# Graph attention on one core: a tile's exponentials in two ScalarE instructions instead of four

## The edit

A tile's 4096 columns are exponentiated by two instructions of 2048 columns, issued at w = 0 and w = 4, in place of four of 1024 columns at w = 0, 2, 4 and 6. The row sums are two partial sums instead of four, and a transpose waits for the half that holds its block. Nothing else moves.

```diff
-        esum = sb("esum", [P, NT, 4])
+        esum = sb("esum", [P, NT, 2])
...
             def probs_columns(layer, t, w):
                 r = NT * layer + t
-                pe.wait_ge(exp_done, 4 * r + w // 2 + 1)
+                pe.wait_ge(exp_done, 2 * r + w // 4 + 1)
                 pe.wait_ge(ev_low, 8 * r + w + 1)
...
-            def exp(layer, t, q):
+            def exp(layer, t, half):
                 r = NT * layer + t
-                if q == 0:
+                if half == 0:
                     act.wait_ge(max_ready, r + 1)
-                part = ring[:, r % FR, q * 2 * CH:(q + 1) * 2 * CH]
+                part = ring[:, r % FR, half * 4 * CH:(half + 1) * 4 * CH]
                 nc.scalar.activation(part, part, ACT.Exp, bias=nmx[:, r % 4:r % 4 + 1],
-                                     accum_out=esum[:, t, q:q + 1]).then_inc(exp_done, 1)
+                                     accum_out=esum[:, t, half:half + 1]).then_inc(exp_done, 1)
...
                 for w in range(8):
-                    if T <= NT and w % 2 == 0:
-                        exp(layer, T - 1, w // 2)
+                    if T <= NT and w % 4 == 0:
+                        exp(layer, T - 1, w // 4)
                     if T < NT - 1 and w == 2:
                         query_high(r + 1)
...
-                for q in range(4):
-                    exp(layer, 0, q)
-                    if q == 1:
+                for half in range(2):
+                    exp(layer, 0, half)
+                    if half == 0:
                         query_high(NT * layer + 2)
```

## The program it belongs to

```python
def _agnn(x, a, beta):
    x_norm = x / jnp.clip(jnp.linalg.norm(x, axis=-1, keepdims=True), EPS, None)
    scores = beta[0] * (x_norm @ x_norm.T)
    scores = jnp.where(a > 0, scores, NEG_INF)
    attn = jax.nn.softmax(scores, axis=-1)
    return attn @ x
h = _leaky(_agnn(h_in, a, beta1))
h = _leaky(_agnn(h, a, beta2))
```

## The kernel as it stood

| | |
|---|---|
| median of 3 runs | 2354.39 us (2353.18 to 2354.51) |
| profiled execution | 2354.83 us, span 2353.1 us |
| TensorE busy over the span | 2296.4 us, 98% |
| VectorE | 2032.6 us, 86% |
| ScalarE | 1597.1 us, 68% |
| exponentials of attention, L1287 | 256 instructions, 294.9 us |
| attention | from about 1341 us to the end |

### Its profile

The page is one execution under the profiler, slowest core; times in us unless marked ns, Lnnn a source line. Parts: engine busy times, 40 slices in busy tenths (PEclk is TensorE's granted clock), DMA queues, the critical chain, the costliest instruction groups (busy, mean ns, idle before and its releaser), DMA issues. The chain is left out here.

```text
span 2353.1 us, 33658 instructions
## 1 busy us (share of the span) xinstructions
PE 2296.4 (98%) x12848; PEld 1967.4 (84%) x12848; DVE 2032.6 (86%) x2713; ACT 1597.1 (68%) x2042; POOL 272.4 (12%) x323
## 2 busy tenths in 40 slices
PE   8999999999999999999999899999999799999997
PEld 5888876888888888888888679999998699999996
DVE  6878998999888888888899988888888689999995
ACT  7777775777777666777777566666667566666664
POOL 0100011111000000000043401111111111111111
PEclk9999999999999999999999999999999899999999
DMA  9999998999999998999999744444444445445440
GB/s 398 393 365 362 387 347 317 361 375 366 390 377 377 349 342 326 359 377 377 366 360 348 282 125 142 147 148 144 144 145 143 129 143 150 147 150 152 148 130 14
DMA packets 108141, 623.73 MB, mean 265 GB/s; under 512 B 12752, under 2 KB 13136, under 8 KB 50640
## 3 DMA queue, kind: packets, MB, share of 16 engines
q1 hardware_dynamic: 103344, 608.22, 71.6%
q0 software_dynamic: 4640, 13.38, 1.7%
HBM read 613.16 MB, written 8.39 MB: 264 GB/s over the span
## 5 line engine op out<-in xcount | busy, mean ns | idle before, releaser
L668 DVE TENSOR_TENSOR low_ring<-raw_ring,high_ring 128x2048 fp32r<-128x2048 f32 x436 | 993.6, 2290 | 145.8 <-ACT high_ring L1132 90.2
L1132 ACT ACTIVATE high_ring<-raw_ring 128x2048 fp32r<-128x2048 f32 x315 | 601.9, 1915 | 203.0 <-PE psum L495 201.4
L490 PE MATMUL psum<-high_ring,xs 128*128 128x512 f32 x1260 | 496.9, 394 | 0.0
L491 PE MATMUL psum<-high_ring,xs 128*128 128x512 f32 x1260 | 490.7, 389 | 0.0
L1292 ACT ACTIVATE pt_h<-psum 128x512 fp32r<-128x512 f32 x512 | 295.5, 597 | 283.6 <-PE psum L602 272.6
L991 DVE TENSOR_TENSOR pt_l<-psum,pt_h 128x512 fp32r<-128x512 f32 x512 | 341.5, 687 | 109.5 <-ACT pt_h L1292 102.9
L590 PE MATMUL psum<-pt_h,xs 128*128 128x256 f32 x2048 | 421.9, 289 | 2.3 <-DVE pt_l L991 2.2
L590 PEld LDWEIGHTS psum<-pt_h,xs 128*128 128x128 f32 x2048 | 334.5, 190 | 12.6 <-DVE pt_l L991 8.0
L495 PE MATMUL psum<-low_ring,xs 128*128 128x512 f32 x1260 | 336.9, 389 | 0.0
L573 PE MATMUL psum<-xs,q_h 128*128 128x512 f32 x1024 | 304.0, 419 | 19.1 <-DVE q_l L969 12.1
L979 DVE CUSTOM_DVE_ANT_0 ring<-psum,ring 128x1024 f32<-128x1024 f32 x256 | 312.3, 1220 | 5.4 <-PE psum L573 5.2
(11 more groups left out here) (155 smaller groups left out, 2040.2 us busy)
## 6 DMA issues: line engine op xcount, KB each, us to landing
raw_ring<-in_adj_t_dram SPq DMA_DIRECT2D x320, 1024.0 KB, 5.3
ring<-in_adj_dram SPq DMA_DIRECT2D x256, 512.0 KB, 3.8
raw_ring<-in_adj_r_dram SPq DMA_DIRECT2D x64, 1024.0 KB, 5.8
raw_ring<-in_adj_dram SPq DMA_DIRECT2D x63, 1024.0 KB, 7.5
x_d<-tmp_r POOLq DMA_DIRECT2D x16, 256.0 KB, 6.3
xr<-x_d POOLq DMA_DIRECT2D x8, 256.0 KB, 8.3
h_d<-hy POOLq DMA_DIRECT2D x16, 128.0 KB, 2.3
x_s<-x_d POOLq DMA_DIRECT2D x16, 128.0 KB, 4.5
```

What stands on the lines that cost most here:

```text
L490: nc.tensor.matmul(o, xs[p % 2][:, 0, u, :], high[:, j, :], start=(u == 0), stop=False)
L491: nc.tensor.matmul(o, xs[p % 2][:, 1, u, :], high[:, j, :], start=False, stop=False)
L668: nc.vector.tensor_tensor(flat(low_tile(T)), raw_tile(T), flat(high_tile(T)).bitcast(fp32), ALU.subtract).then_inc(low_made, 1)
L1132: nc.scalar.activation(flat(high_tile(T)), raw_tile(T), ACT.Copy).then_inc(high_made, 1)
```

## Forecast, written ahead of the run

The prediction took TensorE, without slack, to bound the attention phase; 16.5 us lost in odd steps less about 1 us in filling and draining was given as +15 us, 2369 us, 8 in 10 between 2360 and 2376.

## Timing with the edit

The edit cost 0.68% of the run time.

The kernel became slower: 2370.46 us (2370.38 to 2370.94) against 2354.45 us, ratio 1.0068 with a 95% interval of 1.0055 to 1.0080, or 16.0 us. The profiled spans show the same difference, 2369.2 against 2353.1 us, 16.1 us.

A forecast was written before the change was run, and what follows sets the result against it.

The forecast's parts named there:

- TensorE sets the pace, and what ScalarE saves is worth nothing: Attention phase: TensorE busy 200 of 200 us in layer 0, so ScalarE's savings alone are worth almost nothing.
- The other outcome thought of: Relieved VectorE and ScalarE run ahead, the product finds pt_l ready, only edges gain: 2353 us; within 0.2% given 0.13.
- The longer exponential, put at 0.88 us over the shorter: On ScalarE, one 2048-column exponential takes 0.88 us longer than the 1.16 us of a 1024-column one.
- About 0.6 us for each odd step of layer 0: Layer 0, first product at w = 2: subtraction ends 0.65 us later, so TensorE idles about 0.6 us per odd step.
- The even steps: Even steps have room for the longer exponential, as their products read the probabilities of the step before.
- About 0.5 us for each odd step of layer 1: Layer 1: the weight load already waits 0.32 us on pt_l, so later pt_l costs about 0.5 us per odd step.
- Fifteen odd steps per layer: Odd steps with exponentials, T = 3 to 31, 15 per layer, all lose time: 15 x 0.6 + 15 x 0.5 = 16.5 us.
- A gain of about 1 us in filling and draining: Filling and draining the two layers saves about 1 us, taken off the loss in the odd steps.

## Afterwards

### Why the prediction was right in its cause and total, and wrong in three of its terms

**The main cause.** The change made the kernel 16.0 us slower mainly because in the odd steps ScalarE exponentiates 0.86 us longer ahead of the evictions (1.99 instead of 1.13 us from the start of the exponential to the first eviction), and the first product of that step needs the block which those evictions and VectorE's subtraction deliver. Of the 0.86 us, 0.65 reach TensorE in an odd step of layer 0 and 0.40 in one of layer 1, 13.8 us in 28 such steps. TensorE was busy without a gap there (200.00 of 200 us) and makes none of that up. It is shown by moving only that: with the first exponential of the odd steps behind their first two evictions, and both instructions as long as in the change, the kernel took 2356.99 us instead of 2370.46. With only the first half of a tile's columns split into two instructions again it took 2355.1 us; with only the second half split, 2369.09. With four short instructions, two in a row ahead of the evictions, it took 2381.16 us. So it isn't the length of an instruction as such, but the work queued on ScalarE ahead of what TensorE needs next. The other 2.3 us, outside these steps, are told below.

**TensorE sets the pace, and what ScalarE saves is worth nothing: right.** ScalarE's busy time fell from 1597.1 to 1556.8 us, 40 us, and the kernel became slower. The other outcome thought of, that ScalarE and VectorE so relieved run ahead and the product finds its block ready, didn't come: its matmuls waited for the subtraction 31 times instead of 3. The Trainium skill, "VectorE: DVE Perf Modes", section "The TRN2 errata — SBUF-src ops pay a fixed extra latency per instruction", says that one large operand pays the fixed part once and many small ones pay it each time. This trace agrees: two exponentials of 1024 columns take 2 x 1152 ns, one of 2048 takes 2008, which saves 296 ns. The table in that section of the Trainium skill gives ScalarE 224 cycles of fixed cost from SBUF to SBUF at 1.2 GHz, an estimate of 187 ns; here the measured 296 ns decide. The rule prices the instruction, not its place in the queue.

**The longer exponential, put at 0.88 us over the shorter: right.** By the means of the two pages it is 2008 - 1152 = 856 ns.

**About 0.6 us for each odd step of layer 0: right.** The interval between two tiles' last maxima that holds the odd step grew from 13.85 to 14.50 us, 0.65 at its steady size. Of this, the product's first matmul starts about 0.52 us later relative to the scores ahead of it; from that matmul to the next transposes it is 1.54 us instead of 1.42, as the first weight load no longer hides behind the scores. The even steps didn't change (16.09 us both), as foretold, since their products use blocks of an earlier step.

**About 0.5 us for each odd step of layer 1: too much.** It was 15.71 - 15.31 = 0.40 us. The term rested on a weight load that already waited 0.32 us there for the subtraction; the 0.5 us themselves weren't worked out from rows. What comes later there does count in full, but it comes less late. The subtraction begins 0.63 us behind the start of the first of two evictions where it waits for it (after, 2071.37 and 2072.00), but 1.10 us behind before (2059.24 and 2060.34), since VectorE's masked maximum held it. So 0.47 us of slack took up that much of the 0.86 us, and 0.39 are left. In layer 0 the same gaps were 0.65 and 0.83 us, 0.18 us of slack.

**Fifteen odd steps per layer: one too many.** The intervals between the maxima grow in 14 steps per layer, from tile 5 to tile 31, and not at tile 3 (13.29 and 13.30 us in layer 0). There the maximum holds the subtraction so long that the longer exponential is hidden: it begins 3.01 us behind the maximum of tile 2 in both kernels (1375.87 behind 1372.86, and 1376.90 behind 1373.89). In sum the odd steps cost 8.42 + 5.34 = 13.8 us, not the 16.5 that 15 x 0.6 + 15 x 0.5 gave.

**A gain of about 1 us in filling and draining: wrong in sign.** The stretches outside the odd steps lost 2.3 us together (+1.03, -0.09, +1.40). At the end of layer 1 there are no new scores to fill TensorE's time, and transposes and evictions alternate on two PSUM buffers; an exponential between two evictions holds up that exchange, and the products that TensorE has meanwhile cover only part of it. The transposes of step 32 of layer 1, after, wait for VectorE's subtraction (pt_l):

```profile
2327.04 0.63 PE L602 MATMUL psum<-ident,ring 128*128 128x128 f32 x4 [0.43 <-DVE pt_l L991]
...
2330.58 0.63 PE L602 MATMUL psum<-ident,ring 128*128 128x128 f32 x4 [1.05 <-DVE pt_l L991]
...
2337.05 0.63 PE L602 MATMUL psum<-ident,ring 128*128 128x128 f32 x4 [1.67 <-DVE pt_l L991]
```

The first of these waits was there before, too; the other two weren't. In the kernel before, no wait of this step is longer than this one:

```profile
2317.96 0.63 PE L602 MATMUL psum<-ident,ring 128*128 128x128 f32 x4 [0.43 <-DVE pt_l L991]
```

With either half split, the last stretch takes 42.13 or 42.15 us, with neither 43.06, with both 41.66. With four short instructions in two pairs it takes 43.49 us, so here too it isn't the length of an instruction that counts, but how much stands in one place.

The other two stretches mix the change with the clock. In layer 0 TensorE stands idle ahead of the scores of step 2, waiting for the query (3.84 us before and 3.82 after), and behind that wait its granted clock, of two levels, 1.2 and 2.4 GHz, isn't the same in every trace. In the six traces and two layers the stretch from tile 1 to tile 2 took 14.75 to 15.11 us where the mean granted clock was 0.88 or 0.89 of the full one, and 15.47 to 15.77 us where it was 0.78. The kernel before shows both, 14.75 us in layer 0 and 15.56 in layer 1; the kernel after has them the other way round, 15.77 and 14.98. So the +1.03 us at the start isn't the change's, and the -0.09 us between the layers hides a loss: from tile 31 of layer 0 to tile 0 of layer 1, the drain of layer 0, it took 54.17 us instead of 53.68. The ends thus lost about 0.5 + 1.4 = 1.9 us, and the clock put some 0.4 us on top in these two traces. Why the clock differed wasn't pursued.

So the total, 2369 us foretold and 2370.46 measured, was so close partly by luck, as two errors cancelled: 2.7 us too much for the odd steps, some 2.9 us too little for the ends.

### What to carry to other kernels

Before merging instructions on an engine with idle time, ask what stands behind them in its queue, and when the bounding engine needs that; the shorter busy time bought nothing here, as the work ahead of a needed eviction got longer. If the merged instruction is wanted, put it where the engine idles anyway: moved behind the two evictions that TensorE needed, it cost 2.3 us instead of 16.0. Look at odd and even steps, and at fill and drain, one by one; the same edit was free in the even steps, 0.65 us in the odd ones of one layer and 0.40 in the other's.

### What the runs showed of the hardware

Exponentials in a row follow each other every 1.14 us at 1024 columns, though one takes 1.16 us and is followed by an accumulator read that the trace shows with 0.2 us of its own: with four short instructions in two pairs an exponential ended at 1620.93, its read ran from 1620.82 to 1621.03, and the next exponential started at 1620.91. Two short ones then took 2.27 us up to the first eviction, against 1.99 us for one long one. So merging in place is worth 0.28 us on ScalarE's own time line here, close to the 0.296 us by which the durations of two short ones exceed that of one long one.
